# VectorE and GpSimd programs as loops over two tiles, and eight load slots with a ScalarE copy into one of two operand sets

### Which function is being tuned?

```
x = inputs.reshape(-1, 32, 64)
xt = jnp.transpose(x, (0, 2, 1))                  # B, 64, 32
had = jnp.einsum('bhd,bmd->bhmd', xt, xt)         # products of all pairs h, m
had = had.reshape(B, 32, 64, 64)
iu, ju = jnp.triu_indices(64, k=1)
y = had[:, :, iu, ju].reshape(B, -1)              # 32 x 2016 per sample
```

### What was edited?

VectorE and GpSimd run the first two tiles as straight code and the other fourteen in a loop of seven turns, two tiles a turn. In the loop the values that the waits compare with are computed from the loop's register `it`. For the addresses to be the same in every turn, the operands lie in two sets, one for even and one for odd tiles: a tile is loaded into one of eight slots, and ScalarE copies it from there into its set, before the two copies that it made already. A set is written when both engines are done with the tile two before. The load of a slot's next tile is issued when ScalarE has copied the slot. The first load is issued before ScalarE's warming copy, the next seven after it. SyncE's stores are unchanged.

```diff
 
 P = 128
-SLOTS = 10
+SLOTS = 8
 BUFFERS = 2
-DOUBLED = 2
+SETS = 2
 GROUP = 8
 PAD = 8
-DOUBLED_PAD = 32
+TWICE_PAD = 32
 FIRST_GROUPS = (2, 6, 8, 8, 8)
...
+    LOOPS = (TILES - SETS) // SETS
+    assert LOOPS * SETS + SETS == TILES and SETS * UNITS % BUFFERS == 0
...
-
-        even_odd = ctx.enter_context(nc.sbuf_tensor("even_odd", [P, SLOTS, STRIDE], F32))
-
-        even_twice = ctx.enter_context(nc.psum_tensor("even_twice", [P, DOUBLED, DOUBLED_STRIDE], F32))
+        x_slots = ctx.enter_context(nc.sbuf_tensor("x_slots", [P, SLOTS, F * H], F32))
+
+        even_odd = ctx.enter_context(nc.sbuf_tensor("even_odd", [P, SETS, STRIDE], F32))
+
+        even_twice = ctx.enter_context(nc.psum_tensor("even_twice", [P, SETS, TWICE_STRIDE], F32))
...
@@ -91,81 +95,111 @@
         @block.scalar
         def _(act):
             def load(t):
-                act.dma_start(even_odd[:, t % SLOTS, 0:F * H], x_tiles[t]).then_inc(x_loaded[t % SLOTS], 16)
-
-            def double(t):
-                fields = even_odd[:, t % SLOTS, 0:F * H].rearrange("p (f two d) -> p f two d", two=2, d=D)
+                act.dma_start(x_slots[:, t % SLOTS, :], x_tiles[t]).then_inc(x_loaded[t % SLOTS], 16)
+
+            def spread(t):
+                fields = x_slots[:, t % SLOTS, :].rearrange("p (f two d) -> p f two d", two=2, d=D)
                 even = fields[:, :, 0, :]
-                twice = even_twice[:, t % DOUBLED, 0:F * W].rearrange("p (f w) -> p f w", w=W)
+                twice = even_twice[:, t % SETS, 0:F * W].rearrange("p (f w) -> p f w", w=W)
+                nc.scalar.copy(even_odd[:, t % SETS, 0:F * H], x_slots[:, t % SLOTS, :]).then_inc(x_copied, 1)
                 nc.scalar.copy(twice[:, :, 0:D - 1], even[:, :, 1:D]).then_inc(even_doubled, 1)
                 nc.scalar.copy(twice[:, :, D - 1:W], even).then_inc(even_doubled, 1)
 
-            for t in range(SLOTS):
-                load(t)
+            load(0)
 
             act.wait_ge(sbuf_pads_set, 1)
             nc.scalar.copy(warm[:, :], even_odd[:, 0, F * H:F * H + PAD]).then_inc(act_warm, 1)
-
-            act.wait_ge(psum_pads_set, DOUBLED)
+            for t in range(1, SLOTS):
+                load(t)
+
+            act.wait_ge(psum_pads_set, SETS)
             for t in range(TILES):
                 act.wait_ge(x_loaded[t % SLOTS], 16 * (t // SLOTS + 1))
-                if t >= DOUBLED:
-                    act.wait_ge(upper_computed, len(upper) * first_unit(t - DOUBLED + 1))
-                double(t)
-                u = t - DOUBLED + SLOTS
-                if t >= DOUBLED and u < TILES:
-
-                    act.wait_ge(lower_computed, len(lower) * first_unit(t - DOUBLED + 1))
-                    load(u)
+                if t >= SETS:
+                    act.wait_ge(upper_computed, len(upper) * first_unit(t - SETS + 1))
+                    act.wait_ge(lower_computed, len(lower) * first_unit(t - SETS + 1))
+                spread(t)
+                if t + SLOTS < TILES:
+                    act.wait_ge(x_copied, t + 1)
+                    act.wait_ge(even_doubled, 2 * (t + 1))
+                    load(t + SLOTS)
 
         @block.vector
         def _(dve):
             def multiply(t, fields, buffer, i, m):
-                k, slot = fields[1] - fields[0], t % SLOTS
-                first = bass.AP(even_twice, (t % DOUBLED) * DOUBLED_STRIDE + fields[0] * W + i,
-                                [[DOUBLED * DOUBLED_STRIDE, P], [W, k], [1, m], [1, ROWS - i]])
-                second = bass.AP(even_odd, slot * STRIDE + i * H + i + 1,
-                                 [[SLOTS * STRIDE, P], [0, k], [H + 1, m], [1, ROWS - i]])
+                k, s = fields[1] - fields[0], t % SETS
+                first = bass.AP(even_twice, s * TWICE_STRIDE + fields[0] * W + i,
+                                [[SETS * TWICE_STRIDE, P], [W, k], [1, m], [1, ROWS - i]])
+                second = bass.AP(even_odd, s * STRIDE + i * H + i + 1,
+                                 [[SETS * STRIDE, P], [0, k], [H + 1, m], [1, ROWS - i]])
                 return nc.vector.tensor_tensor(place(buffer, k, i, m), first, second, MULT)
 
-            for s in range(DOUBLED):
-                nc.vector.memset(even_twice[:, s, F * W:F * W + DOUBLED_PAD], 0.0).then_inc(psum_pads_set, 1)
-            dve.wait_ge(psum_pads_set, DOUBLED)
-            for t in range(TILES):
+            for s in range(SETS):
+                nc.vector.memset(even_twice[:, s, F * W:F * W + TWICE_PAD], 0.0).then_inc(psum_pads_set, 1)
+            dve.wait_ge(psum_pads_set, SETS)
+            for t in range(SETS):
                 for n, fields in enumerate(first_plan if t == 0 else plan):
                     c = first_unit(t) + n
                     if n == 0:
                         dve.wait_ge(even_doubled, 2 * (t + 1))
+                        dve.wait_ge(x_copied, t + 1)
                     if c >= BUFFERS:
                         dve.wait_ge(unit_stored[c % BUFFERS], 16 * (c // BUFFERS))
                     for i, m, follows in upper:
                         if follows is not None:
                             dve.wait_ge(upper_computed, len(upper) * c + follows + 1)
                         multiply(t, fields, c % BUFFERS, i, m).then_inc(upper_computed, 1)
+            with dve.Fori(0, LOOPS) as it:
+                for t in range(SETS, 2 * SETS):
+                    for n, fields in enumerate(plan):
+                        c = first_unit(t) + n
+                        if n == 0:
+                            dve.wait_ge(even_doubled, 2 * (t + 1) + it * (2 * SETS))
+                            dve.wait_ge(x_copied, t + 1 + it * SETS)
+                        dve.wait_ge(unit_stored[c % BUFFERS],
+                                    16 * (c // BUFFERS) + it * (16 * SETS * UNITS // BUFFERS))
+                        for i, m, follows in upper:
+                            if follows is not None:
+                                dve.wait_ge(upper_computed,
+                                            len(upper) * c + follows + 1 + it * (len(upper) * SETS * UNITS))
+                            multiply(t, fields, c % BUFFERS, i, m).then_inc(upper_computed, 1)
 
         @block.gpsimd
         def _(pool):
             def multiply(t, fields, buffer, i, m):
-                k, r, at = fields[1] - fields[0], i - D, (t % SLOTS) * STRIDE + D
+                k, r, at = fields[1] - fields[0], i - D, (t % SETS) * STRIDE + D
                 first = bass.AP(even_odd, at + fields[0] * H + r + 1,
-                                [[SLOTS * STRIDE, P], [H, k], [1, m], [1, ROWS - i]])
+                                [[SETS * STRIDE, P], [H, k], [1, m], [1, ROWS - i]])
                 second = bass.AP(even_odd, at + r * H + r + 1,
-                                 [[SLOTS * STRIDE, P], [0, k], [H + 1, m], [1, ROWS - i]])
+                                 [[SETS * STRIDE, P], [0, k], [H + 1, m], [1, ROWS - i]])
                 return nc.gpsimd.tensor_tensor(place(buffer, k, i, m), first, second, MULT)
 
             nc.gpsimd.memset(even_odd[:, :, F * H:STRIDE], 0.0).then_inc(sbuf_pads_set, 1)
             pool.wait_ge(sbuf_pads_set, 1)
-            for t in range(TILES):
+            for t in range(SETS):
                 for n, fields in enumerate(first_plan if t == 0 else plan):
                     c = first_unit(t) + n
                     if n == 0:
-                        pool.wait_ge(x_loaded[t % SLOTS], 16 * (t // SLOTS + 1))
+                        pool.wait_ge(x_copied, t + 1)
                     if c >= BUFFERS:
                         pool.wait_ge(unit_stored[c % BUFFERS], 16 * (c // BUFFERS))
                     for i, m, follows in lower:
                         if follows is not None:
                             pool.wait_ge(lower_computed, len(lower) * c + follows + 1)
                         multiply(t, fields, c % BUFFERS, i, m).then_inc(lower_computed, 1)
+            with pool.Fori(0, LOOPS) as it:
+                for t in range(SETS, 2 * SETS):
+                    for n, fields in enumerate(plan):
+                        c = first_unit(t) + n
+                        if n == 0:
+                            pool.wait_ge(x_copied, t + 1 + it * SETS)
+                        pool.wait_ge(unit_stored[c % BUFFERS],
+                                    16 * (c // BUFFERS) + it * (16 * SETS * UNITS // BUFFERS))
+                        for i, m, follows in lower:
+                            if follows is not None:
+                                pool.wait_ge(lower_computed,
+                                            len(lower) * c + follows + 1 + it * (len(lower) * SETS * UNITS))
+                            multiply(t, fields, c % BUFFERS, i, m).then_inc(lower_computed, 1)
```

3 lines of the change are left out of this document (2 added, 1 removed).

### Where does the old version spend its time?

How to read it: one execution, slowest core, us unless ns; L and a number is a source line. 1 busy time by engine, 2 the same in 40 slices (tenths; PEclk the granted TensorE clock), 3 DMA queues, 4 the chain that set the end, 5 groups by cost and what they waited for, 6 DMA issues and landing times.

```text
span 1272.0 us, 2471 instructions
## 1 busy us (share of the span) xinstructions
DVE 895.8 (70%) x1107; ACT 32.2 (3%) x34; POOL 730.9 (57%) x1110
## 2 busy tenths in 40 slices
DVE  6766858768586675866866866866866866866862
ACT  1000000000000000000000000000000000000000
POOL 6564746647466473655655654655655654755651
DMA  9999999999999999999999999999999999999998
GB/s 381 448 425 437 432 441 424 438 433 428 419 430 430 439 422 423 428 424 446 428 424 444 430 424 422 448 428 422 449 426 424 448 426 425 448 424 426 449 422 365
DMA packets 11684, 545.43 MB, mean 429 GB/s; under 512 B 1296, under 2 KB 1296, under 8 KB 1296
## 3 DMA queue, kind: packets, MB, share of 16 engines
q1 hardware_dynamic: 9360, 528.49, 96.2%
q10 hardware_dynamic: 2304, 16.78, 3.2%
HBM read 16.78 MB, written 528.48 MB: 429 GB/s over the span
## 4 chain that ended last, share of the span: by engine, by line
DMA 62%; DVE 36%; ACTq 0%; issue 0%; ACT 0%; DVEq 0%
DMA out_dram<-products 62%; DVE products L129 36%; ACTq L94 0%; ACT even_twice L101 0%; ACT even_twice L100 0%; DVEq L68 0%; ACT warm L107 0%; ACT L107 0%; DVEq L138 0%
## 5 line engine op out<-in xcount | busy, mean ns | idle before, releaser
L129 DVE TENSOR_TENSOR products<-even_twice,even_odd 128x976 f32<-128x976 f32 (+18 forms) x1105 | 895.7, 887 | 351.0 <-DMA out_dram<-products 342.5
L154 POOL TENSOR_TENSOR products<-even_odd 128x112 f32<-128x112 f32 (+17 forms) x1105 | 730.5, 707 | 513.7 <-DMA out_dram<-products 508.8
L100 ACT COPY even_twice<-even_odd 128x992 f32<-128x992 f32 x16 | 15.8, 988 | 1058.8 <-DVE products L129 1058.8
L101 ACT COPY even_twice<-even_odd 128x1024 f32<-128x1024 f32 x16 | 16.1, 1009 | 0.0
L107 ACT ACT_TABLE_LOAD x1 | 1.3, 1283 | 6.0 <-issue 6.0
L132 DVE MEMSET even_twice<- 128x32 f32 x2 | 0.1, 85 | 0.8 <-PEq L197 0.8
L156 POOL MEMSET even_odd<- 128x80 f32 x1 | 0.2, 165 | 0.3 <-POOLq L197 0.3
L197 POOL MEMSET const-float32-0.0<- 128x1 f32 x1 | 0.1, 98 | 0.2 <-issue 0.2
L107 ACT COPY warm<-even_odd 128x8 f32<-128x8 f32 x1 | 0.2, 197 | 0.0
L197 POOL MEMSET const-uint8-127<- 128x1 uint8 x1 | 0.1, 102 | 0.0
L197 POOL MEMSET const-bfloat16-1.0<- 128x1 bf16 x1 | 0.1, 101 | 0.0
## 6 DMA issues: line engine op xcount, KB each, us to landing
out_dram<-products SPq DMA_DIRECT2D x63, 8064.0 KB, 24.0
even_odd<-x_dram ACTq DMA_DIRECT2D x16, 1024.0 KB, 25.4
out_dram<-products SPq DMA_DIRECT2D x1, 6048.0 KB, 21.3
out_dram<-products SPq DMA_DIRECT2D x1, 2016.0 KB, 12.7
```

The lines of the kernel that those rows point to most:

```text
L100: nc.scalar.copy(twice[:, :, 0:D - 1], even[:, :, 1:D]).then_inc(even_doubled, 1)
L101: nc.scalar.copy(twice[:, :, D - 1:W], even).then_inc(even_doubled, 1)
L129: return nc.vector.tensor_tensor(place(buffer, k, i, m), first, second, MULT)
L154: return nc.gpsimd.tensor_tensor(place(buffer, k, i, m), first, second, MULT)
```

### What were the times without the change?

| What | Value |
| --- | --- |
| time of the profiled execution | 1273.87 us |
| its span, instructions | 1272.0 us, 2471 |
| VectorE busy | 895.8 us (70%), 1107 instructions |
| GpSimd busy | 730.9 us (57%), 1110 instructions |
| ScalarE busy | 32.2 us (3%), 34 instructions |
| transfers | 545.43 MB, mean 429 GB/s; the busy share is 9 tenths or more in 39 of 40 slices, 8 in the last |
| queue of the stores, of the loads | 96.2% and 3.2% of the span of 16 transfer engines |
| chain that ended last | store transfers 62%, VectorE's multiplies 36% |
| start of the first multiply on GpSimd, on VectorE | 5.78 us, 9.42 us |
| issue of the first ten loads on ScalarE's queue | 0.73 us to 5.95 us |

### What did the forecast say?

The prediction took the transfers to bound the kernel, with instruction fetches sharing their engines: 30 more fetch packets times 0.32 us is +9.6 us, or about 1282 us, range 1269 to 1294 us.

### Faster or slower?

New time over old: 1.0023, so close to no change.

The changed kernel takes 1275.57 us, the median of 9 runs (1275.16 to 1277.12), against 1273.18 us before (by now the median of 9 runs too). The ratio of the means is 1.0023, with a 95% interval of 1.0013 to 1.0033. It is slower by 0.2%, where 0.7% was forecast.

A forecast was written before the change was run, and what follows sets the result against it.

The forecast's parts named there:

- slower by more than 0.3% as the likeliest case: Whole run against the kernel before: chance 0.55, beside 0.32 for within 0.3% and 0.13 for faster.
- VectorE's 5 us of waiting: VectorE, per unit: 5.01 us waiting for a buffer to be stored, into which the waits' register arithmetic should fit.
- 30 more fetch packets: Instruction fetches of both engines' loops: seven turns each fetching the body again, about 50 packets instead of 20, +9.6 us.
- the forecast's 65 bytes each: Size per instruction, from the run before: 20 packets of 8 KB for 2,471 instructions.
- case for the other side: Loop body stays next to the engine: about ten packets instead of 20, 3 us less, 1270 us; chance of faster 0.13.
- the 26 KB of its own count: Loop body per engine: 136 multiplies, about 130 waits with a multiply and an add each, some 400 instructions, 3.2 packets.
- 0.32 us per fetch packet: Store pieces of the chain: 23.96 us without a fetch, 24.56 us with two packets, 24.94 us with three.
- the pieces of 23.96 us: Chain that ended last, kernel before: length of a store piece without an instruction fetch.

### Why was the prediction wrong?

The forecast was 1282 us, 8.8 us more than before (its sum, 9.6 us on top of 1273.18 us, gives 1282.8), slower by more than 0.3% as the likeliest case; measured were 1275.57 us, 2.4 us more. The direction was right by luck: the forecast put the cost down to fetches of instructions, and what cost time was their execution. The loops execute 1,808 more instructions, which lengthen the packets of one of the 16 transfer engines, and with straight code in place of the loops the 2.4 us are gone.

**Right: what bounds the kernel, and what costs nothing.** The forecast said that the transfers bind, that loads, stores and ScalarE's copy off the critical path cost nothing, and that the arithmetic on registers fits into VectorE's 5 us of waiting. With the loops taken out and everything else of the change kept, the kernel took 1272.45 us, a ratio of 1.0000 to the kernel before. In the changed kernel VectorE still multiplies for 13.98 us per unit and waits 5.26 us.

**Wrong: the term "30 more fetch packets".** The step was a loop body of some 400 instructions, from a multiply and an add for each wait, fetched anew in each of seven turns. It failed twice. One instruction computes each wait: the 1,808 instructions that the loops add to the straight version's 2,495 are 129 per engine and turn, so a body is some 265 instructions, or 17 KB at the forecast's 65 bytes each. And the body is not fetched again: from 780 to 1220 us, nearly three turns of the loops, no instruction packet appears, and the whole run has 8 where 20 were before. The Trainium skill, "Runtime: NRT & Kernel Launch", section "Instruction fetch mechanics", gives most engines a window of 32 KiB in two blocks and says that a taken branch to a target outside it forces a fetch. The 17 KB fit into such a window, and the trace agrees. The forecast cited the rule, but took a body that stays next to the engine only as its case for the other side, though the 26 KB of its own count fit into the window too.

**Wrong: 0.32 us per fetch packet.** The step read the price from the longer store pieces, in the chain that ended last, beside a fetch, and took the pieces of 23.96 us without one as the pace of the stores. They are not the pace: on average a pair of stores took 38.23 us and not 37.95 us, and in a run of the changed kernel with its buffers moved the pieces stayed at 24.0 to 24.2 us for 300 us and then rose to 24.4 us with no fetch near. The short pieces are most likely transfer engines that catch up. Nor has a fetch one price: a single packet, at 564.6 us of that run, left its piece at 23.97 us, and a single one at 750.8 us in the changed kernel came with a piece of 24.96 us among pieces of 24.4 us. Loops whose waits compare with constants have 14 fetch packets fewer than straight code and took 1273.80 us against 1272.45 us; by the forecast's price they should have been 4.5 us faster. By the forecast's own price the drop from 20 to 8 packets should have made the changed kernel 3.8 us faster, which was the forecast's case for the other side; that did not come either. The same section of the Trainium skill calls the cost of crossing into the next block mostly hidden, and these runs agree, even though the transfers bind.

**Missing: the price of an executed instruction.** This is the main cause of the measured time; the forecast put it at nothing. One of the 16 transfer engines has longer store packets the more instructions are executed: 2395.7 ns per packet of 64,512 bytes in the kernel before, with 2,471 instructions, 2405.4 ns in the changed one, with 4,303. That engine never waits, and once the others have caught up they wait for it. Two stores take 16 of its packets, 38.44 us in the changed kernel, whose pairs of stores took 38.47 us; before, its 38.28 us cannot have been the pace all the time, since the pairs took 38.23 us.

That it is the count and not the loops was shown from both sides. A loop of waits on idle TensorE, added to the unchanged kernel, cost 4.7 us for 2,341 more instructions; constant waits there, without register work, 2.6 us for 1,106; the loops of the change, against the same kernel with straight code, 3.1 us for 1,808. That is about 2 ns per instruction. Loops freed of most of the additional instructions (2,749 in all) lost more than half of the cost. Nine profiled executions, with 145 to 1,674 instructions in the same 440 us, have that engine's packet time on one straight line, at 2.3 ns an instruction.

The price is not paid from the first instruction on. With the multiplies merged into 456 instructions, whose products are not those of the reference, no engine was slow, and the time came to 1271.03 us, only 0.17% below the kernel before, where 2 ns for each of the 2,015 instructions saved would be 4 us.

**Open.** What the slow engine carries beside its packets is not in the trace. The instructions of every execution here, the timed ones too, were recorded for a profile (each has a span on record), and writing such records out could be that load; no run here was without them. So it is not shown that the change costs anything when nothing is recorded.

### What carries over to other kernels?

When a kernel is bound by all transfer engines at once, ask which of them ends last: here 12 fetch packets saved were worth nothing, and a load on that one was paid as soon as the others had caught up. Read the pace of a bound stage from a mean over many rounds, not from the shortest piece between two disturbances, since after a disturbance engines can catch up. And before a loop is priced, count what runs, not only what is stored: a value computed for each wait nearly doubled VectorE's and GpSimd's instructions, and waits that compare with constants took most of that back. Whether an executed instruction costs transfer time in a run that is not recorded has to be measured first.

### What was not expected of the hardware?

An engine that only waits slowed the stores, in runs whose instructions were recorded: 65 turns of 34 waits on TensorE made a kernel that does not use it 4.7 us slower, through one transfer engine whose packets went from 2395.7 to 2406.4 ns. And a loop body of some 17 KB, an estimate from its 265 instructions, ran without a single fetch from 780 to 1220 us.
